# Attention scores in plain fp32 on four 32-row tiles, with masked queries and reordered banks

**Profile.** One profiled execution on the slowest core, in us unless ns is written; L12 is line 12 of the kernel. 1 busy time (PEld: TensorE's weight loads), 2 busy tenths in 40 slices (PEclk: granted clock), 3 DMA queues, 4 the chain that ended last, 5 costly groups with the idle time before them and its releaser, 6 DMA issues. The chain is left out here.

```text
span 2500.2 us, 42766 instructions
## 1 busy us (share of the span) xinstructions
PE 2204.4 (88%) x15549; PEld 1902.0 (76%) x15549; DVE 1572.0 (63%) x3191; ACT 796.8 (32%) x1516; POOL 1262.3 (50%) x1183
## 2 busy tenths in 40 slices
PE   4248999999999994899999999725999999999997
PEld 3127999999999993777777777514999999999996
DVE  7884656656656654667767766695555555555554
ACT  3222323323323322333333333322233233233232
POOL 4565666666666664333433333364444444544444
PEclk8558999999999996999999999856999999999998
DMA  4462323323323322222322322321233233233333
GB/s 135 54 191 52 79 44 79 80 45 79 79 45 80 78 44 53 68 64 65 81 70 61 79 72 61 94 2 60 41 78 77 48 78 76 49 78 76 48 78 42
DMA packets 154529, 172.73 MB, mean 69 GB/s; under 512 B 40928, under 2 KB 134368, under 8 KB 154336
## 3 DMA queue, kind: packets, MB, share of 16 engines
q0 software_dynamic: 61760, 97.21, 20.9%
q1 hardware_dynamic: 92736, 75.10, 11.6%
HBM read 103.73 MB, written 62.20 MB: 66 GB/s over the span
## 5 line engine op out<-in xcount | busy, mean ns | idle before, releaser
L709 DVE CAST f_gh<-f_gelu 128x512 fp32r<-128x512 f32 x514 | 242.4, 472 | 614.3 <-ACT f_gelu L668 610.1
L668 ACT ACTIVATE f_gelu<-f_ps_up 128x512 f32<-128x512 f32 x514 | 307.7, 599 | 974.2 <-PE f_ps_up L71 974.2
L69 PE MATMUL f_ps_out<-f_wdh,f_gh 128*128 128x256 f32 x2048 | 576.1, 281 | 0.2 <-DVE f_gl L64 0.2
L71 PE MATMUL f_ps_out<-f_wdl,f_gh 128*128 128x256 f32 x2048 | 574.2, 280 | 0.0
L70 PE MATMUL f_ps_out<-f_wdh,f_gl 128*128 128x256 f32 x2048 | 572.7, 280 | 0.0
L69 PE MATMUL f_ps_up<-f_xh,f_wgh 128*128 128x512 f32 x1028 | 414.2, 403 | 5.7 <-DVE f_xl L64 5.7
L71 PE MATMUL f_ps_up<-f_xl,f_wgh 128*128 128x512 f32 x1028 | 408.3, 397 | 0.0
L70 PE MATMUL f_ps_up<-f_xh,f_wgl 128*128 128x512 f32 x1028 | 407.6, 396 | 0.0
L69 PEld LDWEIGHTS f_ps_out<-f_wdh,f_gh 128*128 128x128 f32 x2048 | 384.6, 188 | 28.7 <-DVE f_gl L64 6.5
L70 PEld LDWEIGHTS f_ps_out<-f_wdh,f_gl 128*128 128x128 f32 x2048 | 385.1, 188 | 23.3
L71 PEld LDWEIGHTS f_ps_out<-f_wdl,f_gh 128*128 128x128 f32 x2048 | 385.9, 188 | 0.0
(11 more groups left out here) (235 smaller groups left out, 3667.5 us busy)
## 6 DMA issues: line engine op xcount, KB each, us to landing
f_wg_raw<-in_w_gate SPq DMA_DIRECT2D x18, 1024.0 KB, 4.9
f_wd_raw<-in_w_down SPq DMA_DIRECT2D x18, 1024.0 KB, 8.6
a_qd<-a_q SPq DMA_DIRECT2D x512, 32.0 KB, 2.0
a_xb<-after_moe POOLq DMA_DIRECT2D x18, 512.0 KB, 4.6
out_rows<-a_x POOLq DMA_DIRECT2D x17, 512.0 KB, 5.1
dispatch_rows<-a_xn POOLq DMA_DIRECT2D x17, 512.0 KB, 3.8
r_x<-in_x SPq DMA_DIRECT2D x8, 1024.0 KB, 6.9
f_xg<-in_x,f_idx_row POOLq DMA_INDIRECT x136, 2.8
```

Of the source, the lines that this page charges most:

```text
L69: nc.tensor.matmul(out, ah, bh, start=first, stop=False)
L71: return nc.tensor.matmul(out, ah, bl, start=False, stop=final)
L668: nc.scalar.activation(g[s][:], ps_up[s][:], ACT.Gelu).then_inc(g_ready, 1)
L709: nc.vector.tensor_copy(gh[s][:], g[s][:]).then_inc(gh_ready, 1)
```

**Old kernel.**

| | before |
|---|---|
| time, median of 3 runs | 2501.56 us (2500.56 to 2501.57) |
| span of the profiled execution | 2500.2 us |
| TensorE busy | 2204.4 us (88%) |
| VectorE busy | 1572.0 us (63%) |
| GpSimd busy | 1262.3 us (50%) |
| ScalarE busy | 796.8 us (32%) |
| DMA of queries into `qd` | x512, 32.0 KB each |

**Reference program.**

```python
q = (x @ Wq.T + bq).reshape(B, L, H, hd).transpose(0, 2, 1, 3)      # H = 16 heads of hd = 16
k = (x @ Wk.T + bk).reshape(B, L, H, hd).transpose(0, 2, 1, 3)
v = (x @ Wv.T + bv).reshape(B, L, H, hd).transpose(0, 2, 1, 3)
decay = gamma[None, :, None, None] ** idx[None, None, :, None]
scores = jnp.einsum('bhqd,bhkd->bhqk', q, k)
scores = scores * causal[None, None] * decay
out = jnp.einsum('bhqk,bhkd->bhqd', scores, v)
out = out.transpose(0, 2, 1, 3).reshape(B, L, D)
return out @ Wo.T + bo
...
x = x + 0.5 * _L0_ffn_ref(_layernorm(x, axis=-1), ...)
x = x + _L0_attn_ref(_layernorm(x, axis=-1), ...)
x = x + 0.5 * _L0_ffn_ref(_layernorm(x, axis=-1), ...)
```

**Patch.** Queries are multiplied by the parity of their head (ScalarE, two copies `qm`), so that one matmul of 32 rows gives the scores of two heads, side by side in 256 columns; four such matmuls use the four 32-row groups and write four banks. The buffers `q2`, `kh`, `kl`, `qd` and the DMAs into `qd` go. The six working banks get names and orders of their own. The state is summed in PSUM across chunks (`start` only in the first of a row), two of four score banks go through ScalarE and GpSimd instead of one, the centring and scaling of rows are one ScalarE pass instead of two, and loads and stores move from GpSimd's queue to SyncE's; the first of two blocks, with its clears, is merged into the second.

```diff
-USES = (["kv0", "s00", "s01", "s02", "s03", "kv1", "s10", "s11", "s12", "s13", "kv2", "y0", "s20", "s21", "s22", "s23",
-         "kv3", "y1", "q0", "q1", "k0", "k1", "s30", "s31", "s32", "s33", "y2", "y3"])
+PROLOGUE = {"G0": ("xT0",), "G1": ("xT1",), "S0": ("q0", "kv0"), "S1": ("q1",), "S2": ("k0",), "S3": ("k1",)}
+CYCLE = {"G0": ("kv1", "xT0", "kv2", "kv3", "x3T0", "lgu", "lgt"), "G1": ("xT1", "y0", "y1", "x3T1", "y3"),
+         "S0": ("s0", "s1", "q0", "s2", "s3", "kv0"), "S1": ("s0", "s1", "q1", "s2", "s3", "y2"),
+         "S2": ("s0", "s1", "s2", "k0", "s3"), "S3": ("s0", "s1", "s2", "k1", "s3")}
...
# SyncE
+            sp.dma_start(xb[0][:], xv[0]).then_inc(x_in[0], 16)
+            sp.dma_start(xb[1][:], xv[1]).then_inc(x_in[1], 16)
...
-                        for h in range(HH):
-                            rows = slice(h * HD, (h + 1) * HD)
-                            sp.dma_start(qd[t % 2][rows, :, :, h, :].bitcast(F32),
-                                         q2[s][rows, :, :, t * CH:(t + 1) * CH].bitcast(F32)).then_inc(qd_in[t % 2], 16)
+                    sp.dma_start(xb[1 - s][:], xv[b + 3]).then_inc(x_in[1 - s], 16)
...
+                    sp.dma_start(tv[b], xn3[:]).then_inc(xn3_out, 16)
...
+                    sp.dma_start(ov[b], x2[s][:]).then_inc(x2_out[s], 16)
...
# GpSimd
             def masked_scores(t, b):
+                for g in (2, 3):
+                    emptied(pool, f"S{g}", f"s{t}", b)
+                    step_past(pool, c["passed"])
+                    nc.gpsimd.tensor_tensor(ss[t % 2][:, g], ss[t % 2][:, g],
+                                            c["causal"][:].unsqueeze(1).to_broadcast([P, 4, CH]),
+                                            ALU.mult).then_inc(masked, 1)
...
+                    masked_scores(0, b)
+                    values(1, "G0", b)
+                    pool.wait_ge(free["G1"], fills("G1", "xT1", b))
+                    residual(1 - s, 16 * (r + 1 + s))
+                    masked_scores(1, b)
+                    values(2, "G0", b)
+                    masked_scores(2, b)
+                    values(3, "G0", b)
+                    masked_scores(3, b)
+                    values(0, "S0", b)
...
# ScalarE
+            def queries(s, b):
+                emptied(act, "S0", "q0", b)
+                emptied(act, "S1", "q1", b)
+                for e in range(2):
+                    last = nc.scalar.activation(qm[s][:, :, e, :], qt[s][:], ACT.Copy, scale=c["parity"][:, e:e + 1])
+                last.then_inc(qm_ready, 1)
             def scores(t, b):
+                for g in (2, 3):
+                    filled(act, f"S{g}", f"s{t}", b)
+                    nc.scalar.copy(ss[t % 2][:, g], bank[f"S{g}"][:].rearrange("p (h i) -> p h i", h=4)
+                                   ).then_inc(free[f"S{g}"], 1)
...
# VectorE
             def scores(t, b):
-                for g in range(3):
+                for g in range(2):
...
-                    mask = c["head_mask"][:].unsqueeze(1).to_broadcast([P, KD, P])
-                    if i == 0:
-                        nc.vector.tensor_tensor(state[0][:], ps_st[:], mask, ALU.mult).then_inc(st_added, 1)
-                    else:
-                        ch.link(nc.vector.tensor_tensor(fresh[:], ps_st[:], mask, ALU.mult))
-                        nc.vector.tensor_tensor(state[i % 2][:], fresh[:], state[(i - 1) % 2][:],
-                                                ALU.add).then_inc(st_added, 1)
+                    nc.vector.tensor_tensor(state[i % 2][:], ps_st[:],
+                                            c["head_mask"][:].unsqueeze(1).to_broadcast([P, KD, P]),
+                                            ALU.mult).then_inc(st_ready, 1)
...
# TensorE
             def scores(t, b, s):
-                for g in range(4):
-                    bank = take(f"s{t}{g}", b)
-                    k, hs = g // 2, slice(4 * (g % 2), 4 * (g % 2) + 4)
-                    last = three(nc, ps_w[bank][:], kh[s][:, k, pos], kl[s][:, k, pos],
-                                 qd[t % 2][:, 0, k, hs, :], qd[t % 2][:, 1, k, hs, :], True, True)
-                    last.then_inc(full[bank], 1)
+                pe.wait_ge(qm_ready, b + 1)
+                pos = slice(t * CH, (t + 1) * CH)
+                for g in range(4):
+                    take(f"S{g}", f"s{t}", b)
+                for k in range(KD):
+                    for g in range(4):
+                        rows = slice(32 * g, 32 * g + 32)
+                        last = nc.tensor.matmul(bank[f"S{g}"][:, 2 * k * CH:(2 * k + 2) * CH], kt[s][rows, k, pos],
+                                                qm[s][rows, k, :, pos], start=True, stop=True, skip_group_check=True)
+                        if k == KD - 1:
+                            last.then_inc(full[f"S{g}"], 1)
...
             with pe.Fori(0, B) as r:
                 for s in range(RPB):
                     b = RPB * r + s
+                    scores(0, b, s)
+                    keys_values(1, s, "G0", b)
+                    pe.wait_ge(xn_ready, b + 2)
+                    for k in (1, 0):
+                        turn(xn, k, f"G{k}", f"xT{k}", b)
                     scores(1, b, s)
                     outputs(0, b, s, r)
+                    for k in range(KD):
+                        project("q", k, 1 - s, f"S{k}", b)
+                    keys_values(2, s, "G0", b)
+                    result(0, "G1", b)
                     scores(2, b, s)
                     outputs(1, b, s, r)
+                    for k in range(KD):
+                        project("k", k, 1 - s, f"S{2 + k}", b)
+                    keys_values(3, s, "G0", b)
+                    result(1, "G1", b)
                     scores(3, b, s)
                     outputs(2, b, s, r)
+                    turn_rows3(b)
+                    result(2, "S1", b)
                     outputs(3, b, s, r)
+                    keys_values(0, 1 - s, "S0", b)
+                    logits_up(b)
+                    result(3, "G1", b)
+                    logits_turned(b)
```

More of the change, by code:

```diff
@@ L884, in attention, with round_of, fills, filled @@
         NC_ROW = S // CH
[L886 to L924, removed]
+        def round_of(n, b):
+            if b is None:
+                return PROLOGUE[n]
+            return EPILOGUE[n] if isinstance(b, int) else CYCLE[n]
+        def fills(n, use, b):
+            before = 0 if b is None else len(PROLOGUE[n]) + len(CYCLE[n]) * b
+            return before + round_of(n, b).index(use)
+        def filled(eng, n, use, b):
+            eng.wait_ge(full[n], fills(n, use, b) + 1)
+        def emptied(eng, n, use, b):
+            eng.wait_ge(free[n], fills(n, use, b) + 1)
         block = ctx.enter_context(nc.Block())
@@ L929, in _ @@
         def _(sp):
+            sp.dma_start(xb[0][:], xv[0]).then_inc(x_in[0], 16)
+            sp.dma_start(xb[1][:], xv[1]).then_inc(x_in[1], 16)
+            with nc.allow_non_contiguous_dma(reason="two columns of biases"):
+                sp.dma_start(bq_c[:], bq.rearrange("(k p) -> p k", p=P)).then_inc(b_in, 16)
+                sp.dma_start(bk_c[:], bk.rearrange("(k p) -> p k", p=P)).then_inc(b_in, 16)
+            sp.dma_start(bkv_r[:, 1], bv.unsqueeze(0).to_broadcast([P, D])).then_inc(b_in, 16)
+            sp.dma_start(bo_r[:], bo.unsqueeze(0).to_broadcast([P, D])).then_inc(b_in, 16)
+            sp.wait_ge(blank, 1)
+            sp.dma_start(ov[NB], x2[1][:]).then_inc(x2_out[1], 16)
+            sp.wait_ge(xr_ready, 1)
+            sp.wait_ge(xn_ready, 1)
+            sp.dma_start(xb[0][:], xv[2]).then_inc(x_in[0], 16)
             with sp.Fori(0, B) as r:
@@ L946, in _, with residual @@
+            for s in range(2):
+                sp.wait_ge(x2_out[s], 16 * (B + s))
+                sp.wait_ge(x_in[s], 16 * (B + 2 - s))
         @block.gpsimd
         def _(pool):
-            def residual(s, n):
-                pool.wait_ge(xn_ready, n)
-                nc.gpsimd.tensor_tensor(xb[s][:], xb[s][:], bo_r[:].unsqueeze(1).to_broadcast([P, TPB, D]),
+            def residual(s, n_in):
+                pool.wait_ge(x_in[s], n_in)
+                step_past(pool, c["passed"])
+                nc.gpsimd.tensor_tensor(xr[s][:], xb[s][:], bo_r[:].unsqueeze(1).to_broadcast([P, TPB, D]),
@@ new lines, in values @@
+            def values(t, n, b):
+                p = t % 2
+                emptied(pool, n, f"kv{t}", b)
+                step_past(pool, c["passed"])
+                v4 = kv[p][:, 1].rearrange("p (g e d) -> p g e d", e=2, d=HD)
+                x4 = vx[p][:].rearrange("p (g e) d -> p g e d", e=2)
+                nc.gpsimd.tensor_copy(x4[:, :, 0, 0:HD], v4[:, :, 0, :])
+                nc.gpsimd.tensor_copy(x4[:, :, 1, HD:], v4[:, :, 1, :]).then_inc(vx_ready, 1)
+            nc.gpsimd.memset(x2[1][:], 1.0).then_inc(blank, 1)
@@ L975, in _ @@
+            nc.gpsimd.memset(bkv_r[:, 0], 0.0).then_inc(blank, 1)
+            nc.gpsimd.memset(vx[0][:], 0.0).then_inc(blank, 1)
```

(229 more changed lines are left out.)

207 lines of the change are left out of this document (64 added, 143 removed).

**Forecast.** The prediction took TensorE in the attention stage to bound the kernel: 2501.6 us, less 101 for the scores over 16 passes and 4 at the start, gives about 2396. It predicted 2395 us, between 2368 and 2430.

**Outcome.** New time over old: 0.962, so faster.

The changed kernel takes 2405.73 us (median of four runs, 2404.94 to 2407.0) against 2501.06 us of the kernel before on the same chip: a ratio of 0.962, with a 95% interval of 0.9606 to 0.9633.

What follows compares the result with a forecast made beforehand.

Steps and rivals of the forecast that it cites:

- TensorE sets the pace of the attention: Attention stage: TensorE bounds it, busy 34.16 us of a 36.34 us pass of 512 tokens, at full clock; 16 passes.
- A chunk's scores fall to about 1.2 us by a threefold overlap of row tiles: Attention scores of a 128-token chunk: from 2.76 us to 16 x 0.22 / 3 = 1.2 us, if 32-row tiles overlap.
- A pass loses 6.3 us: Attention pass: its scores fall from 11.0 to 4.7 us on TensorE, saving 6.3 us, or 101 us over 16 passes.
- TensorE's idle time stays: Attention pass: the 2.2 us per pass in which TensorE is idle were expected to stay.
- VectorE off the path: Attention: VectorE, busy 26.18 us of a pass, loses work and was claimed not to hold up the pass.
- The new order keeps enough work between scores and outputs: Attention: two or three microseconds of other TensorE work cover the chain from scores to outputs, lengthened by a second GpSimd masking.
- GpSimd's load: Attention pass: 14.05 us before; a second masking adds about 5 us, less 2.4 for the low keys.
- The start gains some 4 us: Start of attention: earlier loads and missing clears take some 4 us off the first transposes' wait of 30.77 us, a guess.
- The other side, row tiles that run one after another: Attention scores: without overlap a chunk takes 3.5 us, 0.75 more than before, ending near 2550 us; chance of slower 0.09.

**Why the prediction was right, and where its sizes were off.**

The prediction said 2395 us, between 2368 and 2430, and the kernel took 2405.73. The main cause of the 95 us is that TensorE's score work for a chunk fell from 2.76 to 1.08 us, since sixteen instructions of 256 columns on four 32-row groups, side by side, take the place of twelve of 512 columns over all rows: with all score matmuls on one row group, the same instructions took 3.65 us at full clock and the kernel 2631.87 us, 226 above the changed one (part of that is a lower granted clock). The saving reaches the time because the other parts of the change keep TensorE from waiting: with the scores alone in the old banks and order the kernel took 2474.65 us, as TensorE waited for 5.1 us of a pass and the granted clock fell to 0.95; with all but the scores it took 2478.36 us. So each alone saves 26 or 22 us, and both together 95.

- TensorE sets the pace of the attention: right. Over 15 passes it was busy for 532.36 of 555.2 us before and for 440.79 of 475.6 after, at full clock in both. The pass that the prediction used, 36.34 us, was cut 0.7 short; it takes 37.0.
- A chunk's scores fall to about 1.2 us by a threefold overlap of row tiles: right, and a little better, 1.08 us. Sixteen instructions take 3.65 us on one row group and 1.08 on four, an overlap of 3.4. The Trainium skill (TensorE: Matmul & The Clock Gate, "Measured speedup vs the span model") has a measured speedup of 3.07 times for four tiles of 32 rows and 512 columns; with two fp32 instructions of 256 columns each, this case lies somewhat above it.
- A pass loses 6.3 us, since TensorE's idle time stays: this is the term that was mis-sized. A pass lost 5.3 us. The scores took 6.7 off (4 x 1.68), but TensorE's busy time fell by only 6.1; about 0.4 of the difference is the gap of 0.21 us in place of 0.12 in front of each chunk's scores, and the rest was not traced. And its idle time rose from 1.5 to 2.3 us instead of staying. The prediction put VectorE off the path, and that step missed: 33.2 of the 34.8 us that TensorE was idle over 15 passes were waits that ended at VectorE. The largest was for the low half of the third chunk's outputs (values go into the fp32r matmuls as a high and a low half), 16.7 us over 15 passes, because VectorE normalised the next rows in front of it and did so slowly beside GpSimd's mask. With that low half moved ahead the kernel took 2383.65 us, so 22 us had been lost there.
- The new order keeps enough work between scores and outputs, although GpSimd gets a second mask: right. No wait of TensorE for the mask shows over the 15 passes. GpSimd's load comes to 16.7 us of a pass by the prediction's figures (14.05 + 5 - 2.4) and was 14.5, because three DMA issues of 0.75 to 0.78 us each left its queue too. The banks count for much: with the keys and values of three chunks put into a score bank the kernel took 2432.84 us, 27 more than the changed one. How the 47 us that neither half saves alone divide between banks, order, state, masks and loads was not separated.
- The start gains some 4 us, a guess: too small, and by luck this offset half of the miss above, 12 us at both ends instead of 4 against 85 us in the passes instead of 101. First transposes come 4.1 us earlier, of which 1.3 arose before attention began. The first pass, from those transposes to its logits, loses 10.3 us (59.35 to 49.06), twice a later pass's 5.3; in the kernel before, its first keys' transposes waited 4.58 us for the low keys, which no longer exist (they now wait 1.46 for the keys), and its first scores 2.15 us for the copies of queries. After the last pass's logits another 2.9 us go, 1.3 of them where ScalarE centres and scales the rows in one 2.07 us step instead of two of 1.70. With 16 x 5.3 = 85 this makes 97 us: 85 + 2.8 + 5.0 + 2.9 and the 1.3.
- The other side, row tiles that run one after another: it did not come, and was priced too low. The prediction gave it 3.5 us per chunk and 2550 us. With all scores on one row group a chunk's took 3.65 us at full clock and the kernel 2631.87 us; in its profiled run, of 2650.58 us, the granted clock was 0.84 in the attention.

**What to carry to other kernels.**

Matmuls with a contraction of 32 rows can be placed on four row groups and four PSUM banks; before counting on the gain, compare the work of one group with that of all four, since swapping the order of issue changed nothing here. When the bound engine gets faster, the banks that it fills can decide whether the time follows: give what is made shortly before a multi-bank step a bank of its own, and read the waits again after the change. In a neighbour's queue, put what the bound engine waits for ahead of work for the next pass.

**What the hardware showed that was not expected.**

- Row groups went through their own instructions whatever the order of issue. With the four instructions of one group next to each other, four still started within 0.1 us and the next four about 0.3 us later, and the time was the same (2405.88 us). With all sixteen on one row group they started 0.22 us apart, so four within 0.1 us are not of one group; and the increment that closes each group came with the last four instructions, not with every fourth. The trace does not name the row group of an instruction.
- The granted clock fell though TensorE hardly paused: 0.84 over 14 passes at 98.8% busy with all scores on rows 0 to 31, with stretches at 0.50, the lower of the two levels (1.2 GHz); in one of them a chunk's scores took 7.19 us. With four row groups (the changed kernel) it was 1.00 at 92.7% busy. In the kernel with the scores alone, 85.6% busy with waits, it was 0.95. What the clock answers to was not tested.
- VectorE's normalising slowed down beside GpSimd. Four instructions took 2.47 us while GpSimd masked scores, and 1.38 us when moved away from it; over 15 passes single ones took 401 to 1361 ns in the changed kernel and 404 to 412 ns with the call moved. In the changed kernel the 30 of 60 that overlapped a mask were the slow ones, and the longest ended about 0.15 us after the mask did. The Trainium skill (SBUF — State Buffer, "Who interferes with whom") says that the two engines share one pair of ports, which one instruction holds to its end while the other waits, and that this form of VectorE instruction can take it; the trace agrees.
